# A graph network's edge list: GpSimd scatters 50 of 167 edge columns instead of 100, TensorE permutes 117 instead of 67

## The chip, the cores and the metric

The program runs on one core of one Trainium2 chip. The metric is the device time of one execution in microseconds (us). The kernel before took 2487.7 us (median of three runs, 2482.96 to 2495.9). The core has five instruction streams that meet only at semaphores: TensorE (PE, its weight loads PEld), VectorE (DVE), ScalarE (ACT), GpSimd (POOL) and SyncE (SP); SP, ACT and POOL also issue DMA transfers.

## What is computed

Four residual blocks run over 1250 rows of 1024 floats: a graph network, a mixture of experts, a relational graph network, a second mixture of experts. Only the start of the first block matters here:

```python
x = x + gnn(layernorm(x), edge_index, edge_weight, ...)
# gnn:
h   = sigmoid(x @ wenc.T + benc)
h2  = h @ conv_weight
msg = h2[src] * edge_weight[:, None]                 # 21250 edges
agg = segment_sum(msg, dst, num_segments=1250)
hout = agg + h @ lin_weight.T
```

To sum the messages the kernel wants the edges sorted by the tile of 128 rows that they point to. The sorted edge list is 128 lanes by 184 slots, and each entry has two numbers: a packed word (source, type, destination row) and the edge's weight.

## The kernel before, in words

The 21250 edges lie in 167 columns of 128 (`ET`). VectorE computes a lane and a slot for every edge (`sort`, and the lines after it), and then each column is put into the list in one of two ways.

- **Scattered columns** (the last `SCATTERED` of them, 100 before). GpSimd issues one indirect DMA a column (line 905): 128 records of 8 bytes go to their places in `list_dram`. When all have landed, SP loads that list back into `l_part` (lines 635 to 637).
- **Permuted columns** (the first `PERMUTED = ET - SCATTERED`, 67 before). VectorE makes a column's one-hot matrices in `room`, three operations (lines 2178 to 2180; tile `room`, read from the PSUM bank `pair` and from `U`), and raises `perm_ready`. TensorE multiplies them (line 1057) and sums all columns in one PSUM bank (`list_bank`), raising `perm_done` after each. `room` holds four columns, so VectorE's column t waits until TensorE has done column t - 4 (`perm_done >= t - 3`, line 2176).

At the end VectorE adds the two lists and unpacks the words (lines 2188 to 2198), raises `list_ready`, makes the first one-hot tiles (lines 2214 and 2215) and clears `agg` (line 2235).

TensorE does not give the permuted columns a time of their own. They are dealt out between the steps of two products (line 1079, `h`, 12 groups of 8 steps; line 1098, `h2`, 10 groups of 4 steps): from the third group of the encoder on, `next_column` issues one column after each step as long as there are any. So there are 80 places in the encoder and 40 in `h2`, and the assertion at line 1105 wants all columns gone by then. The first eight groups of the encoder are 512 columns wide, the last four 256. Two tiles of row transposes (line 1034) follow some of the groups.

ScalarE takes each finished group out of PSUM (line 1599 for `h`, line 1554 for copies), stores `h2` to memory (line 1612), and from there GpSimd gathers the source rows of the 184 slots (line 914). The gathers wait for the stored `h2` and for `list_ready`; TensorE's sums by slot (lines 1115 and 1116) and VectorE's additions into `agg` (line 2228) follow.

What sets the pace of GpSimd's writes before is this, with `written` the number of columns already written:

```python
if written >= 8 and written % 4 == 0:
    pool.wait_ge(perm_ready, written // 2 - 3)
pool.indirect_dma_start(list_dram, bass.IndirectOffsetOnAxis(ap=e_at[:, t:t + 1], axis=0),
                        e_rec[:, t, :], None).then_inc(scattered, 16)
```

Of the kernel before, what the change touches and what calls it, by code (L numbers as in the profile page):

```python
# [44 lines left out]
RING = 8  # L45
RING0 = 16
BATCH = 4
SCATTERED = 100
PAIRS = (N_EDGES + NT * (2 * P - 1)) // (2 * P)
SLOTS = 2 * PAIRS  # L50
RING1 = 7
# [46 lines left out]

PERMUTED = ET - SCATTERED

# [74 lines left out]
def build(nc, a, out):  # L175
    ctx = ExitStack()
    with ctx:
# [3 lines left out]
        def sem(name):  # L181
            return ctx.enter_context(nc.semaphore(name))
# [291 lines left out]
        perm_ready, perm_done = sem("perm_ready"), sem("perm_done")  # L474
# [127 lines left out]
        def _(sp):  # L602
# [31 lines left out]
            sp.dma_start(list_dram[0:P * SLOTS, :].rearrange("(p s) c -> p (s c)", s=SLOTS), room[:, 0, 0:2 * SLOTS]).then_inc(list_zero, 16)  # L634
            sp.wait_ge(scattered, 16 * SCATTERED)
            sp.wait_ge(t_full, T_LN1 + 2 * NT)
# [243 lines left out]
        def _(pool):  # L880
# [19 lines left out]
            pool.wait_ge(scatter_ready, 1)  # L900
            for t in range(ET - SCATTERED, ET):
                written = t - (ET - SCATTERED)
                if written >= 8 and written % 4 == 0:
                    pool.wait_ge(perm_ready, written // 2 - 3)
                pool.indirect_dma_start(list_dram, bass.IndirectOffsetOnAxis(ap=e_at[:, t:t + 1], axis=0),  # L905
                                        e_rec[:, t, :], None).then_inc(scattered, 16)

# [2003 lines left out]
```

## Time and profile before

| | |
|---|---|
| timed runs, median of three (range) | 2487.7 us (2482.96 to 2495.9) |
| profiled execution, span from first to last instruction | 2611.6 us |
| busy in the span: PE, DVE, ACT, POOL | 2363.0, 1623.0, 993.7, 885.2 us |
| the edge list's stretch: first permuted column to last | 46.6 to 207.8 us |
| last matmul of `h2` ends | 248.5 us |
| `scattered` writes, first to last issue | 47.4 to 188.0 us |
| first gather of `h2` rows | 252.1 us |

The profiled execution's own time is known only as its span; what lies around the span is not told. The span is 123.9 us longer than the median of the timed runs. Times in all views count from the first instruction of the span. In a view of instructions in order, the last bracket is the engine's idle time before an instruction and who ended it; "remote" there, and "another core or an unknown queue" in the chain, mean that no instruction of the profile was found that ended the wait, and "issue" that nothing the profile shows was waited for.

### The profile page before, as it was taken

How to read it: one execution, taken by the hardware profiler on the slowest of the kernel's cores; microseconds unless marked ns; L12 is line 12 of the kernel's file. 1: busy time of each engine (PE TensorE's matmuls, PEld its weight loads, DVE VectorE, ACT ScalarE, POOL GpSimd, SP SyncE). 2: the span in 40 equal slices, each digit the busy share in tenths (PEclk: the TensorE clock that was granted, in tenths of full speed). 3: DMA queues.
4: the chain of work that ended last, by engine and by line, in shares of the span. 5: the costliest groups of instructions: out<-in, count | busy, mean ns of one | idle time of the engine just before them, and what ended most of it. 6: DMA issues, size and time to landing. Idle time of an engine off the chain costs nothing.

```text
span 2611.6 us, 30845 instructions
## 1 busy us (share of the span) xinstructions
PE 2363.0 (90%) x10104; PEld 1779.6 (68%) x10104; DVE 1623.0 (62%) x2527; ACT 993.7 (38%) x1763; POOL 885.2 (34%) x843
## 2 busy tenths in 40 slices
PE   6578788897999979999999999999899898995998
PEld 3234233365787758877788888888777676874886
DVE  8243566756546447655455455457888889775665
ACT  4001122334334334312212212216788887544333
POOL 2651666600111215565520000014345563211543
PEclk9789899998999989999999999999999998997999
DMA  4002666623555447543533543537777786438884
GB/s 153 1 4 104 184 177 180 176 74 114 172 149 174 155 176 258 179 168 120 190 140 121 189 145 116 201 136 245 237 254 266 282 307 226 161 119 294 299 313 178
DMA packets 196050, 466.18 MB, mean 179 GB/s; under 512 B 29704, under 2 KB 30472, under 8 KB 195928
## 3 DMA queue, kind: packets, MB, share of 16 engines
q1 hardware_dynamic: 98248, 213.31, 23.5%
q0 software_dynamic: 64272, 190.20, 22.9%
q10 hardware_dynamic: 33408, 61.13, 6.2%
q8 instruction: 65, 1.06, 0.2%
q14 instruction: 57, 0.47, 0.1%
HBM read 364.20 MB, written 105.98 MB: 180 GB/s over the span
## 4 chain that ended last, share of the span: by engine, by line
PE 78%; DVE 9%; DMA 4%; issue 4%; another core or an unknown queue 3%; ACT 2%; DVEq 1%; POOL 0%; ACTq 0%; SPq 0%; POOLq 0%
PE pair L1377 8%; PE pair L1375 8%; PE pair L1376 8%; PE pair L1116 4%; PE pair L1393 3%; PE pair L1396 3%; PE pair L1413 2%; PE pair L1414 2%; PE pair L1415 2%; DVE U L2228 2%; PE pair L1098 2%; PE pair L1079 2%; PE pair L1261 2%; PE pair L1263 2%
## 5 line engine op out<-in xcount | busy, mean ns | idle before, releaser
L1554 ACT ACTIVATE sq_h<-quad 128x512 fp32r<-128x512 f32 x196 | 121.7, 632 | 461.7 <-PE pair L1377 411.3
L972 POOL DMA_INDIRECT rows_y<-y_rows,l_row x184 | 208.8, 1135 | 210.4 <-PE pair L1396 181.4
L1375 PE MATMUL pair<-sq_h,xh 128*128 128x512 f32 x700 | 273.6, 391 | 6.4 <-DVE sq_l L2549 4.6
L1376 PE MATMUL pair<-sq_h,xl 128*128 128x512 f32 x700 | 272.4, 389 | 0.0
L1377 PE MATMUL pair<-sq_l,xh 128*128 128x512 f32 x700 | 272.4, 389 | 0.0
L2637 DVE SCALAR_TENSOR_TENSOR low_y<-rows_y,l_inv,high_y 128x1024 fp32r<-128x1024 f32 x184 | 234.4, 1284 | 47.9 <-ACT high_y L1554 44.0
L914 POOL DMA_INDIRECT XT<-h_rows,l_src x184 | 177.5, 965 | 151.3 <-DMA h_rows<-OS 63.1
L1554 ACT ACTIVATE high_y<-rows_y,l_inv 128x1024 fp32r<-128x1024 f32 x184 | 210.5, 1144 | 41.7 <-PE pair L1396 26.5
L949 POOL DMA_INDIRECT inv_ring<-inv_count,at_ring x184 | 191.2, 1039 | 74.7 <-issue 56.2
L2549 DVE TENSOR_TENSOR sq_l<-quad,sq_h 128x512 fp32r<-128x512 f32 x196 | 131.1, 696 | 105.7 <-ACT sq_h L1554 83.8
L1116 PE MATMUL pair<-XT,XN 128*128 128x504 f32 x368 | 196.5, 669 | 0.0
L2228 DVE TENSOR_TENSOR U<-pair,U 128x512 f32 x184 | 127.0, 690 | 109.6 <-PE pair L1116 62.6
L1375 PEld LDWEIGHTS pair<-sq_h,xh 128*128 128x128 f32 x700 | 131.4, 188 | 38.1 <-DVE sq_l L2549 8.3
L963 POOL COPY X<-bias_u 128x1024 f32<-128x1024 f32 x10 | 10.7, 1123 | 418.9 <-PE pair L1377 418.9
L1377 PEld LDWEIGHTS pair<-sq_l,xh 128*128 128x128 f32 x700 | 131.4, 188 | 27.5
L1376 PEld LDWEIGHTS pair<-sq_h,xl 128*128 128x128 f32 x700 | 131.4, 188 | 26.6
L1393 PE MATMUL pair<-high_y,hot 128*128 128x512 f32 x368 | 117.7, 401 | 27.7 <-DVE low_y L2637 27.5
L1554 ACT ACTIVATE XN<-hot,l_w 128x128 f32<-128x128 bf16 x184 | 59.5, 389 | 214.0 <-DVE hot L2215 109.1
L1413 PE MATMUL pair<-wh,xh 128*128 128x512 f32 x320 | 126.4, 395 | 2.0 <-DVE wl L2692 1.9
L1414 PE MATMUL pair<-wh,xl 128*128 128x512 f32 x320 | 125.9, 393 | 0.0
L1415 PE MATMUL pair<-wl,xh 128*128 128x512 f32 x320 | 125.8, 393 | 0.0
L905 POOL DMA_INDIRECT list_rows<-e_rows x100 | 95.9, 959 | 86.5 <-DVEq L2170 40.8
(391 smaller groups left out, 5595.6 us busy)
## 6 DMA issues: line engine op xcount, KB each, us to landing
quad<-in_L_gnn_weight SPq DMA_DIRECT2D x28, 1024.0 KB
xh<-sum_parts SPq DMA_DIRECT2D x14, 1280.0 KB
xl<-sum_parts SPq DMA_DIRECT2D x14, 1280.0 KB
y_rows<-u ACTq DMA_DIRECT2D x70, 256.0 KB
tok_raw<-in_L_ffn_w SPq DMA_DIRECT2D x8, 2048.0 KB
tok_raw<-in_L_ffn_w SPq DMA_DIRECT2D x16, 1024.0 KB, 13.2
x_rows<-X SPq DMA_DIRECT2D x20, 512.0 KB, 6.4
pair<-pair_rows SPq DMA_DIRECT2D x18, 512.0 KB
```

What stands on the lines that cost most here:

```text
L949: pool.indirect_dma_start(inv_ring[:, k:k + 1], None, inv_rows, bass.IndirectOffsetOnAxis(ap=at_ring[:, 0, k:k + 1], axis=0)).then_inc(inv ...
L972: pool.indirect_dma_start(rows_y[s % RING1][:], None, y_rows, bass.IndirectOffsetOnAxis(ap=l_row8[:, s:s + 1], axis=0)).then_inc(y_in[s % ...
L1116: mm(sum_bank[s % 4][:, 0:EMBC], hot[:, s % RING, :], rows_h2[:, s % RING0, 0:EMBC], start=True, stop=True).then_inc(slot_summed, 1)
L1375: mm(o, high[:, k, :], sq_h[:, k, :], start=(k == 0), stop=False)
L1376: mm(o, low[:, k, :], sq_h[:, k, :], start=False, stop=False)
L1377: last = mm(o, high[:, k, :], sq_l[:, k, :], start=False, stop=(k == KE - 1))
L1393: mm(o[:, cols], hot_s, high[:, cols], start=first, stop=False)
L1413: mm(o, xh[:, m, k, :], wh[:, k, :], start=(k == 0), stop=False)
L1414: mm(o, xl[:, m, k, :], wh[:, k, :], start=False, stop=False)
L1554: return nc.scalar.activation(dst, src, func, **kw)
L2228: v.tensor_tensor(agg[:, bass.ds(t, 1), :], sum_bank[s % 4][:].rearrange("p (o n) -> p o n", o=1), agg[:, bass.ds(t, 1), :], ALU.add).then ...
L2637: v.scalar_tensor_tensor(low_y[s % RING1][:], rows_y[s % RING1][:], l_inv[:, s:s + 1], high_y[s % 3][:].bitcast(F32), ALU.mult, ALU.subtra ...
```

## The change

`SCATTERED` becomes 50, so `PERMUTED` becomes 117. GpSimd's write number `written` (from the fifth on) waits until VectorE has made `2 * written - 6` columns; before, every fourth write from the ninth on waited for `written // 2 - 3`.

```diff
-SCATTERED = 100
+SCATTERED = 50
...
-                if written >= 8 and written % 4 == 0:
-                    pool.wait_ge(perm_ready, written // 2 - 3)
+                if written >= 4:
+                    pool.wait_ge(perm_ready, 2 * written - 6)
                 pool.indirect_dma_start(list_dram, bass.IndirectOffsetOnAxis(ap=e_at[:, t:t + 1], axis=0),
                                         e_rec[:, t, :], None).then_inc(scattered, 16)
```

On TensorE, at the end of the encoder and in `h2`, where the 67 columns of before had run out (`XT,W` is the encoder's step, `room` a permuted column, `W,U` a step of `h2`, `hotr,hot` the first sum by slot), there stood:

```order
L1079 MATMUL pair<-XT,W 128x256
L1057 MATMUL pair<-room 128x368
L1079 MATMUL pair<-XT,W 128x256 x13
L1098 MATMUL pair<-W,U 128x512 x40
L1115 MATMUL pair<-hotr,hot_155 128x8
```

Now a column stands behind each of those 13 encoder steps and behind the first 37 of the 40 steps of `h2`; the program's order at the end of `h2` reads:

```order
L1098 MATMUL pair<-W,U 128x512
L1057 MATMUL pair<-room 128x368
L1098 MATMUL pair<-W,U 128x512 x3
L1115 MATMUL pair<-hotr,hot_155 128x8
L1116 MATMUL pair<-XT,XN 128x504
```

Fifty instructions of line 1057 have moved in, and nothing else on TensorE has moved.

On GpSimd, at the writes into the list (`list_rows<-e_rows`), the first rows before were:

```order
L897 MEMSET room 128x4096
L905 DMA list_rows<-e_rows 31728x2 [waits scatter_ready,list_zero]
L905 DMA list_rows<-e_rows 31728x2 x7
L905 DMA list_rows<-e_rows 31728x2 [waits perm_ready]
L905 DMA list_rows<-e_rows 31728x2 x3
L905 DMA list_rows<-e_rows 31728x2 [waits perm_ready]
```

and now all of them are:

```order
L897 MEMSET room 128x4096
L905 DMA list_rows<-e_rows 31728x2 [waits scatter_ready,list_zero]
L905 DMA list_rows<-e_rows 31728x2 x3
L905 DMA list_rows<-e_rows 31728x2 [waits perm_ready] x46
L914 DMA XT<-h_rows,l_src 128x512 [waits os_out2,os_out1,os_out3,os_out0,list_ready]
```

Four writes run free and the other 46 wait one by one for VectorE's columns. VectorE has 150 more operations (lines 2178 to 2180, 50 times), all ahead of line 2188; SP's order is the same.

## Rows read from the trace of the kernel before

**Rows 1.** The page: the span; the chain that ended last, by engine.
```profile
span 2611.6 us, 30845 instructions
PE 78%; DVE 9%; DMA 4%; issue 4%; another core or an unknown queue 3%; ACT 2%; DVEq 1%; POOL 0%; ACTq 0%; SPq 0%; POOLq 0%
```

**Rows 2.** The chain by line in 46:212, in 249:540 and in 1350:1750.
```profile
by line: another core or an unknown queue 31.5%; PE pair L1057 22.1%; PE pair L1079 21.9%; issue 11.5%; DVE room L2180 4.1%; DVE room L2179 4.1%; DVE room L2178 3.8%; PE pair L1034 1.1%
by line: PE pair L1116 36.8%; DVE U L2228 20.5%; another core or an unknown queue 10.9%; issue 8.2%; PE pair L1098 6.3%; DVE X L2246 3.0%; DVEq L2228 2.0%; DVE U L2242 1.6%; DVE hot L2215 1.5%; DMA XT<-h_rows,l_src 1.2%; DVE dec_l L2254 1.2
by line: PE pair L1375 33.4%; PE pair L1376 33.3%; PE pair L1377 33.3%
```

**Rows 3.** Timeline of VectorE: start us, us, instruction, idle before.
```profile
47.64 0.34 DVE L2178 TENSOR_SCALAR room<-pair,U 128x128 f32<-128x128 f32 x1
48.65 0.34 DVE L2178 TENSOR_SCALAR room<-pair,U 128x128 f32<-128x128 f32 x1
...
59.04 0.35 DVE L2178 TENSOR_SCALAR room<-pair,U 128x128 f32<-128x128 f32 x1 [0.37 <-PE pair L1057]
...
68.66 0.35 DVE L2178 TENSOR_SCALAR room<-pair,U 128x128 f32<-128x128 f32 x1 [8.51 <-remote]
```

**Rows 4.** Timeline of TensorE (one fp32 matmul shows as two instructions).
```profile
49.98 1.02 PE L1079 MATMUL pair<-XT,W 128*128 128x512 f32 x2
...
51.45 1.02 PE L1079 MATMUL pair<-XT,W 128*128 128x512 f32 x2
...
60.57 0.78 PE L1057 MATMUL pair<-room 128*128 128x368 f32 x2
...
118.86 1.04 PE L1034 MATMUL pair<-ident,XN 128*128 128x128 f32 x8
...
188.61 0.59 PE L1079 MATMUL pair<-XT,W 128*128 128x256 f32 x2
...
189.66 0.59 PE L1079 MATMUL pair<-XT,W 128*128 128x256 f32 x2
...
207.58 5.77 PE L1079 MATMUL pair<-XT,W 128*128 128x256 f32 x26
213.97 34.57 PE L1098 MATMUL pair<-W,U 128*128 128x512 f32 x80 [0.61 <-issue]
```

**Rows 5.** Timeline of ScalarE.
```profile
126.16 0.60 ACT L1554 ACTIVATE XT<-pair 128x512 f32<-128x512 f32 x1 [7.04 <-remote]
```

**Rows 6.** Timeline of GpSimd.
```profile
47.41 1.12 POOL L905 DMA_INDIRECT list_rows<-e_rows  x1 [40.77 <-DVEq L2170]
...
96.80 0.96 POOL L905 DMA_INDIRECT list_rows<-e_rows  x1 [0.30 <-issue]
105.03 0.96 POOL L905 DMA_INDIRECT list_rows<-e_rows  x1 [7.27 <-DVE room L2180]
...
188.04 0.95 POOL L905 DMA_INDIRECT list_rows<-e_rows  x1 [0.30 <-issue]
252.07 0.97 POOL L914 DMA_INDIRECT XT<-h_rows,l_src  x1 [63.07 <-DMA h_rows<-OS]
```

**Rows 7.** Chain of waits in order: start us, us, what.
```profile
46.21 0.87 PE pair L1034 x8
...
49.52 0.62 PE pair L1057 x2
```

**Rows 8.** SP's queue: the load of the scattered list.
```profile
190.16 0.32 SPq L637 DMA_DIRECT2D XN<-list_rows  x1
```

**Rows 9.** View of the tile `list_rows`: the same load, issue to landing.
```profile
DMA to landing us min/median/max: 3.0/3.0/3.0
```

**Rows 10.** VectorE: first and last list operation, the clearing of `agg`.
```profile
207.78 0.35 DVE L2188 TENSOR_TENSOR l_w<-pair,XN 128x184 f32<-128x184 f32 x1 [1.51 <-PE pair L1057]
...
210.84 0.35 DVE L2198 SCALAR_TENSOR_TENSOR l_inv_at<-l_tmp,l_rel 128x184 int32<-128x184 f32 x1
...
214.17 4.33 DVE L2235 MEMSET U<- 128x5120 f32 x1 [1.02 <-issue]
```

## The prediction

> **What bounds the kernel now.** I read three views in this order: the page for the whole, the chain of waits by line for the stretches around the change, then the timelines of the engines in one of them. The page's chain is TensorE for 78%, so TensorE's time is the kernel's time wherever TensorE has no wait; but 3% of the chain goes to "another core or an unknown queue" and 4% to "issue", although the program has one core [rows 1]. The chain by line tells where that time is. From 46 to 212 us, while GpSimd scatters its columns, 43.0% of 166 us (71.4 us) goes to these two names; from 249 to 540 us, while GpSimd gathers the 184 slots, 19.1% of 291 us (55.6 us); from 1350 to 1750 us, with nothing on GpSimd, none [rows 2]. The two stretches hold 127.0 us of it together.
>
> The timelines show what such a wait is. VectorE's column 12 may start when TensorE has done column 8. That matmul ended at 61.35 us (60.57 + 0.78) [rows 4], yet column 12 starts at 68.66, 7.3 us later, with "remote" as releaser [rows 3]. ScalarE has the same: the transposes of 118.86 us ended at 119.90 [rows 4], the copy that waits for them starts at 126.16 [rows 5]. So TensorE's signals arrive late, for two engines, after GpSimd's writes have run back to back for some 12 us; the first columns beside the same writes run 1.01 us apart without any loss (47.64 and 48.65) [rows 3].
>
> **Where the choice lies.** The profiled span is 2611.6 us [rows 1], the median of the timed runs 2487.7: the profiled execution has 123.9 us that the timed ones don't have. The late signals come to 127.0 us. No other time in the chain is as large and as unexplained, and I take the two for the same: the late signals belong to the execution with the profiler on, and the timed runs have few of them or none. The Trainium skill has a rule against this (Runtime: NRT & Kernel Launch, The ~15us preamble/postamble breakdown): the profile's total stands about 6.2 us over the runtime's time whatever the kernel, so the profiler would not slow the program. By that rule the waits would be the timed runs' own and the sum would be rival A's; the measured 123.9 us disagrees with it here.
>
> **The change part by part, without the late signals.**
>
> *TensorE, added.* A column is two instructions of line 1057, 0.62 us on the chain [rows 7]. It is not hidden in a step: a 512-wide encoder step with its column takes 1.47 us (49.98 to 51.45), a 256-wide one 1.05 us (188.61 to 189.66), a 256-wide one without a column 5.77 / 13 = 0.44 us, and a step of `h2` 34.57 / 40 = 0.86 us [rows 4]. Fifty more columns cost 50 x 0.62 = 31.0 us, all on TensorE.
>
> *The stretch added up.* After the transposes that end at 47.08 us [rows 7], before: 48 steps x 1.47 = 70.6, three pairs of transposes x 0.87 = 2.6, 19 x 1.05 = 20.0, 5.8 without columns, 0.6 and 34.6 for `h2`: its end would be 181.3 us. The trace has 248.5 (213.97 + 34.57) [rows 4], 67.2 us later; the chain's 71.4 is the same thing. Now: 70.6, 2.6, 32 x 1.05 = 33.6, 0.6, 34.6 and 37 x 0.62 = 22.9: 212.0 us.
>
> *VectorE.* 117 columns at 1.01 us [rows 3] are 118 us from 46.6 on, to 165 us at the earliest: less than TensorE needs, so VectorE follows TensorE and costs nothing. If that cover were gone, VectorE would be the bound at 1.01 against 1.05 us in the 256-wide steps, still not.
>
> *GpSimd, removed.* Writes come 1.27 us apart (40 from 47.41 to 96.80) [rows 6], so 50 fewer take 63 us off GpSimd. Without late signals that is worth nothing: 100 writes at this pace end near 173.7; SP's load follows 2.1 us after the last one's start [rows 6, 8], lands in 3.0 [rows 9], VectorE's list operations take 3.4 [rows 10]: list ready near 181. The gathers began 3.5 us after `h2`'s last matmul [rows 4, 6], here at 184.8, so the list was early by some 3 us. This is also the limit: had GpSimd been much slower than 1.27 us, its writes would have been on the path.
>
> *The new wait.* Write w waits for VectorE's column 2w - 6, and only later writes and then the gathers are queued behind it. The last needs 92 columns: 80 are done by 154 us, 12 more x 1.48 give 172 us, and TensorE works until 212. No cost.
>
> *The list's end, moved.* The last column now comes before the last three steps of `h2`, 2.6 us before its end, and the list operations take 3.4: ready 0.8 us after `h2`, and the gathers start 3.5 us after it. The clearing of `agg` ended 10.7 us after the first list operation [rows 10], so 8.1 us after `h2`, before the first sum can be added (first gather 3.5, its landing and two passes more). It hides; not hiding it would cost at most its own 4.3 us [rows 10], hence the upper end.
>
> The sum is +31 us: in timed runs 2487.7 + 31 = **2519 us**. Against the profiled execution's own span the sum has the other sign: with bursts of four writes at most and then one in two columns (2.9 us), I expect the late signals of this stretch to go, `h2` to end at 212 in place of 248.5, and a span near 2575.
>
> **The rivals.**
>
> *A: the late signals are the chip's, and the timed runs have them too (faster).* Mechanism: GpSimd's descriptor writing, back to back, holds up the signals to VectorE, and TensorE runs dry. The place is line 1057, whose matmuls wait for VectorE; price 248.5 - 212.0 = 36.5 us: 2451 us. It decides when over 46% (31 of 67.2 us) of the waits are in the timed runs. For it: the waits start after long bursts and end when GpSimd pauses (it paused 7.27 us before 105.03 [rows 6]). Against it: the 123.9 us must then be somewhere else, and no other stretch offers them. The Trainium skill has a mechanism for it (SBUF - State Buffer, SBUF: two separate sides): GpSimd and a VectorE operation in a two-port mode, or with two SBUF inputs, exclude each other for a whole instruction, and ScalarE and TensorE never wait so. By it VectorE would gain with every write that goes; but the trace has undisturbed columns beside the writes and a late ScalarE, so it is not this port.
>
> *B: the timed runs have a part of the waits (within 0.5%).* Between 28% and 64% of 67.2 us would put the time within 12 us of 2488. For it: the two sums, 127.0 and 123.9, need not be the same thing to the last microsecond, and VectorE's and TensorE's ring of four leaves little slack. Against: it needs another 20 to 40 us of profiler's time elsewhere.
>
> *C: GpSimd's writes are the bound in the timed runs.* If a write took 1.5 us there, the list would come 23 us later, and the change would pay 31 and get 20 back: 2499 us. Nothing in the profile shows such a write. I count it with B.
>
> **How the numbers follow.** About 0.5% (12 us) can be told from no change. Forecast, slower by 31 us: 0.67. A: 0.20. B and C, and a weak case of the forecast: 0.13. The forecast's own range is 2508 to 2525 (a tenth to a sixth of the waits real, or the clearing not hidden). The range that leaves out 2 in 10 reaches into A without its whole: 2458 to 2526.
>
> **What would show it.** In the profile of the changed kernel: 117 x 0.62 us of line 1057; VectorE's waits marked "remote" gone between 60 and 190 us; no pair of writes closer than 2.5 us after the fourth, but for catching up; `h2`'s last matmul near 212 us and the first gather 3.5 us later; the stretch from 249 to 540 shifted and unchanged. A shorter span together with a longer timed run would prove the forecast's reason. A timed run under 2475 us proves it wrong: then the late signals are the chip's. A last column later than 212 us with waits on line 1057 would say that the pacing does not do its work.

## The result, and the profile after

The changed kernel takes 2523.5 us in the median of 4 runs (2514.8 to 2525.0); the kernel before took 2488.7 (4 runs, 2483.0 to 2495.9). The ratio is 1.012, with a 95% interval of 1.0097 to 1.0142: slower by 34.8 us by the medians, 24 to 35 by the interval. The forecast was 2519, slower by 31.

The page of the changed kernel: the span, TensorE's busy time and the chain by engine.

```profile
span 2523.2 us, 31145 instructions
...
PE 2362.9 (94%) x10204; PEld 1791.0 (71%) x10204; DVE 1679.8 (67%) x2677; ACT 993.9 (39%) x1763; POOL 826.6 (33%) x793
...
PE 85%; DMA 5%; DVE 5%; issue 2%; ACT 2%; POOL 1%; DVEq 0%; ACTq 0%; SPq 0%; POOLq 0%
```

The execution shown took 2525.0 us, 1.8 more than its span. The kernel before had 123.9 us between its span [rows 1] and the median of its first three timed runs. The span fell by 88.4 us while the time rose by 34.8, and "another core or an unknown queue" has left the chain. So a subtraction of the two profiles would give the wrong sign. TensorE's busy time misleads too: 2362.9 us here and 2363.0 in the trace of before, although 50 columns have been added; a second profile of the kernel before (first experiment) has 2332.6.

The chain by line in 46:212 of the changed kernel, against the first line of [rows 2]:

```profile
by line: PE pair L1057 43.6%; PE pair L1079 35.2%; PE pair L1098 19.5%; PE pair L1034 2.1%
```

TensorE alone carries these 166 us, without a wait. Columns (line 1057) have 43.6% of it, 72.4 us.

TensorE's timeline at `h2`'s end and at the first sum (start, us, instruction, idle before and its releaser):

```profile
209.72 0.78 PE L1057 MATMUL pair<-room 128*128 128x368 f32 x2
210.34 1.02 PE L1098 MATMUL pair<-W,U 128*128 128x512 f32 x2
211.19 0.78 PE L1057 MATMUL pair<-room 128*128 128x368 f32 x2
211.81 2.74 PE L1098 MATMUL pair<-W,U 128*128 128x512 f32 x6
221.68 0.17 PE L1115 MATMUL pair<-hotr,hot 128*128 128x8 bf16 x1 [7.12 <-DMA XT<-h_rows,l_src]
```

The last column stands ahead of the last three steps of `h2`, as forecast. A step with its column takes 1.47 us (209.72 to 211.19), one without 0.86. `h2` ends at 214.6 (212.0 forecast).

GpSimd's timeline: the paced writes, the last write, the first gather (against [rows 6]).

```profile
57.33 0.96 POOL L905 DMA_INDIRECT list_rows<-e_rows  x1 [1.20 <-DVE room L2180]
60.28 0.96 POOL L905 DMA_INDIRECT list_rows<-e_rows  x1 [2.00 <-DVE room L2180]
63.23 0.96 POOL L905 DMA_INDIRECT list_rows<-e_rows  x1 [2.00 <-DVE room L2180]
...
170.57 0.96 POOL L905 DMA_INDIRECT list_rows<-e_rows  x1 [2.00 <-DVE room L2180]
218.08 0.98 POOL L914 DMA_INDIRECT XT<-h_rows,l_src  x1 [46.55 <-DMA h_rows<-OS]
```

The writes come 2.95 us apart, and the last one starts 47.5 us before the gather that is queued behind them, so the new wait costs nothing. That gather waits for `h2`'s store, not for the list.

VectorE's timeline: first and last list operation, the clearing of `agg`, the first sum added (against [rows 10]).

```profile
212.01 0.35 DVE L2188 TENSOR_TENSOR l_w<-pair,XN 128x184 f32<-128x184 f32 x1 [4.80 <-PE pair L1057]
...
215.07 0.35 DVE L2198 SCALAR_TENSOR_TENSOR l_inv_at<-l_tmp,l_rel 128x184 int32<-128x184 f32 x1
...
218.40 4.33 DVE L2235 MEMSET U<- 128x5120 f32 x1 [1.02 <-issue]
223.89 0.69 DVE L2228 TENSOR_TENSOR U<-pair,U 128x512 f32 x1 [1.17 <-PE pair L1116]
```

The list is ready 0.9 us after `h2`'s end (0.8 forecast), and the clearing ends 1.2 us before the first sum can be added: both hide, as forecast.

What the two profiles leave open is the baseline. Where does `h2` end in an undisturbed execution of the kernel before? And did the change take the late signals away, by its count or by its pacing, or was the first trace alone in having them?

### The profile page after: what moved, and what is told of

Its sections match the earlier page's. It is cut to its first block, busy times and chain, and to the rows that moved or that the text cites. A ratio compares the mean times of both kernels' runs of the same rounds, so it can differ in the third digit from the quotient of the medians.

```text
span 2523.2 us, 31145 instructions
## 1 busy us (share of the span) xinstructions
PE 2362.9 (94%) x10204; PEld 1791.0 (71%) x10204; DVE 1679.8 (67%) x2677; ACT 993.9 (39%) x1763; POOL 826.6 (33%) x793
## 4 chain that ended last, share of the span: by engine, by line
PE 85%; DMA 5%; DVE 5%; issue 2%; ACT 2%; POOL 1%; DVEq 0%; ACTq 0%; SPq 0%; POOLq 0%
PE pair L1375 9%; PE pair L1376 9%; PE pair L1377 9%; PE pair L1116 5%; PE pair L1393 3%; PE pair L1057 3%; PE pair L1079 3%; PE pair L1396 3%; PE pair L1098 3%; PE pair L1413 3%; PE pair L1414 3%; PE pair L1415 3%; PE pair L1261 2%; PE pair L1262 2%; PE pair L1263 2%
## 5 line engine op out<-in xcount | busy, mean ns | idle before, releaser
L972 POOL DMA_INDIRECT rows_y<-y_rows,l_row x184 | 200.4, 1089 | 213.5 <-PE pair L1396 187.9
L1116 PE MATMUL pair<-XT,XN 128*128 128x504 f32 x368 | 188.0, 636 | 0.0
L2228 DVE TENSOR_TENSOR U<-pair,U 128x512 f32 x184 | 127.0, 690 | 46.5 <-DVE U L2228 22.9
L1396 PE MATMUL pair<-low_y,hot 128*128 128x512 f32 x368 | 115.2, 394 | 0.0
## 6 DMA issues: line engine op xcount, KB each, us to landing
tok_raw<-in_L_ffn_w SPq DMA_DIRECT2D x16, 1024.0 KB, 14.9
```

The costliest lines, as they stand in the source:

```text
L972: pool.indirect_dma_start(rows_y[s % RING1][:], None, y_rows, bass.IndirectOffsetOnAxis(ap=l_row8[:, s:s + 1], axis=0)).then_inc(y_in[s % ...
L1116: mm(sum_bank[s % 4][:, 0:EMBC], hot[:, s % RING, :], rows_h2[:, s % RING0, 0:EMBC], start=True, stop=True).then_inc(slot_summed, 1)
L1396: done = mm(o[:, cols], hot_s, low[:, cols], start=False, stop=last)
```

## The experiments

The theory was the forecast's: 0.62 us of TensorE for each column that GpSimd doesn't write, nothing given back elsewhere, and late signals that the timed runs don't have. The main rival was its A: the late signals are the chip's own. Ratios are to the kernel before, run on the same chip: 2495.1 us in the median beside the first four experiments, 2493.8 beside the last four.

| run | written / permuted | pacing | us | ratio, 95% interval |
|---|---|---|---|---|
| the kernel before again | 100 / 67 | old | 2495.5 | 1.0002, 0.9990 to 1.0014 |
| fifty, old pacing | 50 / 117 | old | 2528.1 | 1.0141, 1.0116 to 1.0165 |
| hundred, no pacing | 100 / 67 | none | 2494.1 | 1.0004, 0.9988 to 1.0019 |
| seventy-five | 75 / 92 | old | 2509.9 | 1.0069, 1.0041 to 1.0097 |
| fifty blind columns | 100 / 67 + 50 blind | old | 2528.2 | 1.0131, 1.0103 to 1.0158 |
| hundred and twenty | 120 / 47 | none | 2520.6 | 1.0102, 1.0076 to 1.0128 |
| groups later, 104 | 104 / 63 | old | 2493.8 | 0.9996, 0.9982 to 1.0011 |
| the changed kernel again | 50 / 117 | new | 2527.2 | 1.0124, 1.0098 to 1.0150 |

**The kernel before again.** No edit. Expected:

> The kernel before, unchanged, once more: 100 columns written by GpSimd, the old pacing. Theory (the late signals of the one trace of before belong to that execution and not to the timed runs): the time stays near 2488 us (2483 to 2496), and if this run's own profiled execution has a span within 3 us of its time, the trace shows h2's last matmul near 181 to 186 us, no releaser named remote on VectorE between 60 and 190 us, and sums that end some 50 us earlier than in the first trace. If the profiler always disturbs this kernel, the span is again near 2611 us with some 120 us of late signals, and the timed runs again near 2488. Rival (the waits are the chip's, in the timed runs too): the time of an execution equals its span and TensorE stands some 67 us longer before h2's end in it.

Measured: this time its profiled execution took 2498.1 us with a span of 2496.3. The page's line on the engines, the chain by line in 46:212, and pieces of the chain at `h2`'s end:

```profile
PE 2332.6 (93%) x10104; PEld 1772.7 (71%) x10104; DVE 1623.7 (65%) x2527; ACT 994.4 (40%) x1763; POOL 883.6 (35%) x843
...
by line: PE pair L1079 35.2%; PE pair L1057 25.0%; PE pair L1098 22.9%; PE pair L1116 8.0%; DMA XT<-h_rows,l_src 5.1%; PE pair L1034 2.1%; issue 1.3%; DMA h_rows<-OS 1.2%; POOL XT L914 0.6%; ACT OS L1554 0.4%; PE pair L1115 0.1%; POOLq L910
...
169.63 14.61 PE pair L1098 x34
...
184.89 2.00 DMA h_rows<-OS
...
187.74 3.67 DMA XT<-h_rows,l_src
```

GpSimd's timeline of the same execution: the third and fourth write, the last, the first gather.

```profile
50.07 0.96 POOL L905 DMA_INDIRECT list_rows<-e_rows  x1 [0.31 <-issue]
51.34 0.96 POOL L905 DMA_INDIRECT list_rows<-e_rows  x1 [0.30 <-issue]
...
172.53 0.96 POOL L905 DMA_INDIRECT list_rows<-e_rows  x1 [0.30 <-issue]
187.74 0.97 POOL L914 DMA_INDIRECT XT<-h_rows,l_src  x1 [14.25 <-DMA h_rows<-OS]
```

And VectorE's first and last list operation in it:

```profile
178.09 0.35 DVE L2188 TENSOR_TENSOR l_w<-pair,XN 128x184 f32<-128x184 f32 x1 [37.72 <-DMA XN<-list_rows]
...
181.15 0.35 DVE L2198 SCALAR_TENSOR_TENSOR l_inv_at<-l_tmp,l_rel 128x184 int32<-128x184 f32 x1
```

The same 100 writes, back to back at 1.26 us on average (125.15 us for 99), and not one late signal. `h2` ends at 184.2 and not at 248.5 [rows 4]. The last sum by slot starts at 428.0 where the first trace has 531.5: 103.5 us earlier, not the 50 expected, since the waits among the gathers are gone too. The list is ready at 181.5, 2.7 us before `h2`'s end and 6.2 before the first gather, and the gather waits for `h2`'s store. Rival A falls: what the change could have removed isn't there. In this kernel and in every run of the experiments, time and span differ by 1.8 to 1.9 us, and of all the timed runs of the kernel before none is above 2502. The first profile caught one disturbed execution.

**Fifty columns, old pacing.** The count without the new rule:

```diff
-SCATTERED = 100
+SCATTERED = 50
```

> Half of the change: 50 columns written by GpSimd and 117 permuted, but the old pacing, so that the writes come back to back (1.25 to 1.27 us apart, all done some 64 us after the first). Theory: the count alone sets the time, 50 x 0.62 us: 2519 to 2524 us, no difference from the changed kernel that can be told. Rival (writes back to back hold up TensorE's signals in every execution, and the new pacing is what avoids it): some part of the first 64 us of writes is lost; at the rate of the first trace (67 us lost over 127 us of writes) 34 us, so about 2557 us.

Measured: +33 us. GpSimd's timeline in it (the second and third write, the last, the first gather):

```profile
48.85 0.96 POOL L905 DMA_INDIRECT list_rows<-e_rows  x1 [0.30 <-issue]
50.11 0.96 POOL L905 DMA_INDIRECT list_rows<-e_rows  x1 [0.31 <-issue]
...
109.46 0.96 POOL L905 DMA_INDIRECT list_rows<-e_rows  x1 [0.30 <-issue]
215.78 0.97 POOL L914 DMA_INDIRECT XT<-h_rows,l_src  x1 [105.36 <-DMA h_rows<-OS]
```

The last write starts at 109 us in place of 171 in the changed kernel, the first gather still waits for `h2`'s store, and the ratio can't be told from the changed kernel's (1.0120 and 1.0124). All of VectorE's waits for a column's place between 46 and 212 us, 31.5 us, end with line 1057, none with "remote": the rival falls. The count is the whole change, as far as the intervals tell; the pacing moves GpSimd's writes within time that it has to spare.

**A hundred, no pacing.**

```diff
-                if written >= 8 and written % 4 == 0:
-                    pool.wait_ge(perm_ready, written // 2 - 3)
```

> The kernel before with 100 columns written and no pacing at all: GpSimd never waits for VectorE. Theory: in timed runs GpSimd is never ahead by enough for the old waits to bind (a write takes 1.27 us, half a column of TensorE 0.74 us), so the time is that of before, 2483 to 2496 us. Rival (the old waits keep GpSimd off VectorE in timed runs): slower than before by over 12 us.

Measured: no difference from before, with the span again 1.8 us under the time. The pieces of its chain at `h2`'s end, where line 1096 is line 1098 of the others:

```profile
167.69 13.75 PE pair L1096 x32
...
182.09 3.07 DMA h_rows<-OS
...
186.01 0.97 POOL XT L912
```

`h2` ends at 181.4. The forecast's sum over the disturbed trace had put it at 181.3.

**Seventy-five.** `SCATTERED = 75`, old pacing.

> 75 columns written, 92 permuted, the old pacing: a point half way. Theory: a straight line in the number of columns on TensorE, 25 x 0.62 = 15.5 us over before: about 2504 us (by the measured difference of 34.8 us, 17.4 us and 2506). Rival C (GpSimd's 100 writes were on the path in timed runs and 75 are not): less than 10 us over before, under 2499 us. Rival of a knee on the other side (GpSimd and VectorE slow each other): over 2515 us.

Measured: +14.8 us for 25 columns (10 to 24 by the interval), so 0.59 us a column against 0.66 over all 50. The times alone leave room for a bend; the chain at `h2`'s end is sharper:

```profile
172.23 24.05 PE pair L1098 x56
```

`h2` ends at 196.3, against 181.4 (hundred, no pacing) and 211.7 (the changed kernel again): 14.9 us for the first 25 columns, 15.4 for the next. It is a straight line. Rival C, GpSimd's writes as the bound at 100, falls: by it these 25 columns would have cost under 10 us, and the gather of the kernel before again, which waits for `h2`'s store, would have waited for the list.

**Fifty blind columns.** TensorE's work of the change alone, with the number of writes and VectorE's columns of before. The blind results are overwritten by the first column:

```diff
                 pe.wait_ge(perm_ready, t + 1)
+                if first:
+                    for _ in range(50):
+                        mm(list_bank[:, 0:2 * SLOTS], perm_lane[:, k, :], perm_val[:, k, :], start=True, stop=True)
                 mm(list_bank[:, 0:2 * SLOTS], perm_lane[:, k, :], perm_val[:, k, :],
```

> The kernel before (100 columns written, 67 permuted, old pacing), with TensorE multiplying its first column 50 times more, each result overwritten: TensorE's 50 columns of the change without its fewer writes and without VectorE's 50 more columns. Theory (TensorE's columns are the whole cost, fewer writes give nothing back): 50 x 0.62 = 31.0 us over before, about 2526 us where before is 2495 on this chip, no difference from the changed kernel beyond 6 us; h2 ends near 212 to 215 us and the first gather starts 3.5 us later. Rival (part of the change's cost is VectorE's 50 columns or the list that ends with h2, or GpSimd's fewer writes pay part of it back): over 6 us away from the changed kernel run beside it.

Measured: +34.4 us; the changed kernel beside it +33.4. Pieces of its chain: the blind columns (line 1059 here), then `h2` (line 1101):

```profile
48.78 30.92 PE pair L1059 x100
...
178.51 34.59 PE pair L1101 x80
...
213.75 2.00 DMA h_rows<-OS
```

The 50 columns stand on the chain for 30.9 us, 0.62 each, and `h2` ends at 213.1. This kernel has neither VectorE's 50 more columns nor 50 fewer writes, and its time is that of the changed kernel: so the two together are worth nothing that can be told. That neither hides the other is read from the traces: with 100 writes and with 50 the first gather waits for `h2`'s store, and in the changed kernel VectorE's columns wait for TensorE's and not the other way (no wait of TensorE in 46:212).

**A hundred and twenty.** The other way: `SCATTERED = 120`, without the pacing.

> The other way: 120 columns written, 47 permuted, no pacing (the old rule would wait for more columns than there are). Theory (at 100 the list is ready some 3 to 6 us before it is needed, so GpSimd's 1.26 us per write is next): the last write starts at 47.4 + 119 x 1.26 = 197.5 us, the first gather 9.3 us later at 206.8 in place of 184.9 to 187.7: 19 to 22 us slower than before, about 2515 us. Rival (only TensorE's columns count): 20 x 0.62 = 12.4 us faster than before, about 2483 us.

Measured: +26.8 us (by the interval 19 to 32). Pieces of the chain from the last write on (lines are two lower here):

```profile
200.43 2.10 DMA list_rows<-e_rows
202.55 2.42 DMA XN<-list_rows
205.07 0.35 DVE l_w L2186
...
208.12 0.36 DVE l_inv_at L2196
208.80 4.07 DMA XT<-h_rows,l_src
```

Now the chain runs from GpSimd's last write through the load and the list operations to the first gather. TensorE's 12.4 us less are worth nothing, and the late list costs more than they would have brought. The last write came at 200.4 where 197.5 was expected, for GpSimd stood still for 3.0 us before the write at 192.9 and nothing in the profile ended that wait. The first gather came at 208.8 where 206.8 was expected, 21 to 23 us later than in the two profiles with 100 writes. That accounts for the profiled execution, 2516.5 us and the shortest of its four, 22.7 over before; what made the median 4 us longer wasn't traced. The kernel before thus stands close to the knee: fewer writes cost 0.62 us each on TensorE; more cost a write each on GpSimd, once the few us by which the list is early are used up.

**Groups later, 104 written.** A try to beat both kernels, by an earlier start of the writes:

```diff
-SCATTERED = 100
+SCATTERED = 104
...
-            slot_groups(l_tile[:], l_tmp[:], SLOTS, NT)
...
+            slot_groups(l_tile[:], l_tmp[:], SLOTS, NT)
             dve.wait_ge(perm_done, PERMUTED)
```

> A try to beat both: VectorE computes l_tile (slot_groups, 4.6 us, read only by the list operations) after its columns and not ahead of them, so that GpSimd's writes start near 42.7 us in place of 47.4, and 104 columns are written. Theory: the slack of the list and these 4.6 us pay for 4 more writes (each takes 1.26 of list time and takes 0.62 off h2's end, 1.88 together); TensorE has 4 columns fewer, 2.5 us: about 2492 us where before is 2495, which may not be told from it. Rival (VectorE's place was hidden and the list is late): the first gather starts over 2 us after h2's last store has landed, and the time is that of before or above.

Measured: 0.9996, not to be told from before. Its chain at `h2`'s end:

```profile
164.74 17.18 PE pair L1098 x40
...
182.57 3.44 DMA h_rows<-OS
```

The writes began at 42.7 us, as expected. `h2` ends at 181.9, 2.3 us earlier than in the kernel before again (2.5 expected). But `h2`'s store takes 3.4 us here in place of 2.0, and 1.4 us are given back at once (it took 3.1 in the run without pacing, so it varies by itself). The gain is real on `h2`'s end and less than the whole time can show.

**The changed kernel again.** No edit.

> The changed kernel once more, on the chip of these runs. Theory: 31 us over before (24 to 35 by the first comparison's interval), and a profiled execution without late signals again.

Measured: +33.4 us; the profiled execution took 2527.5 us with a span of 2525.7. Its chain at `h2`'s end:

```profile
209.14 2.59 PE pair L1098 x6
...
212.38 1.99 DMA h_rows<-OS
...
215.23 3.55 DMA XT<-h_rows,l_src
```

`h2` ends at 211.7 (212.0 forecast).

## Why the prediction was right, and where it was not

- **What bounds the stretch**: right. TensorE's own time from the transposes to `h2`'s end. The sum over the disturbed trace gave 181.3 for before and 212.0 for the change; undisturbed executions have 181.4 (hundred, no pacing) and 211.7 (the changed kernel again). Executions with a slow first encoder group (below) have 184.2 and 214.6. The difference is 30.3 both times, against 31.0. So the agreement to 0.1 us for before goes with a fast first group, which the trace behind the sum had too.
- **50 x 0.62 us**: right, and it is all of the cost. The blind columns show it without the rest of the change: 30.9 us on the chain.
- **Late signals not in the timed runs**: right. This was the choice that decided the sign, and the gap of 123.9 us between span and median was the evidence for it. That 127.0 and 123.9 lay so close was in part luck: the same trace also lost time to matmuls at a lower clock (last section). The Trainium skill (Runtime: NRT & Kernel Launch, The ~15us preamble/postamble breakdown) has the profile's total some 6.2 us above the runtime's time for every kernel. The span here is another quantity, from first to last instruction, so no run here tests the 6.2, and the forecast was not right to hold 123.9 against it: the 123.9 lie between the span of one execution and the times of others. Within one execution the span is 1.8 to 1.9 us below the device time in all of the experiments; so a gap of 123.9 was a sign of something amiss in that execution.
- **"The late signals belong to the execution with the profiler on"**: wrong as a rule on the profiler. Both later profiles of 100 back-to-back writes have none. It was that one execution, whatever had disturbed it. From this the second miss follows: **"a span near 2575" and "the stretch from 249 to 540 shifted and unchanged"**. The late signals of the gathers went as well as those of the writes, so the span came out at 2523.2. The step that failed is the one from **"bursts of four writes at most"** to signals that come in time: with unbroken bursts, at 50 and at 100 writes, they come in time too.
- **"End when GpSimd pauses"**, said for rival A: misread. VectorE's wait that ended at 68.66 [rows 3] ended amid writes that ran on to 96.80, and what ended the pause before 105.03 was VectorE's column [rows 6]: GpSimd paused because VectorE was late.
- **The proof named beforehand**, a shorter span with a longer time, occurred, but it is weaker than was said there: another undisturbed execution of the kernel before has a short span as well. The proof is that execution.
- **GpSimd's 50 writes worth nothing, the new wait free, the clearing hidden**: right, by the experiments with the old pacing and the blind columns, and by VectorE's rows above.
- **The list was early by some 3 us**: right in kind, too small in size. It was ready at 181 as forecast, but the forecast's 3 us count to the first gather, and that comes 6.2 us after the list in the kernel before again and 5.5 in the one without pacing, where `h2` ended later or its store took longer than the forecast had it. Twenty more writes put the list on the path.
- **31 against 33 to 35 us**: the medians of the four kernels with 50 more columns on TensorE are all 2 to 4 us above the sum, and each interval holds 31.0. The last sum starts 31.1 us later in the first profile of the changed kernel than in the kernel before again (428.0 to 459.1), and 31.5 later in its second than in the one without pacing (426.2 to 457.7). What follows the last sum takes 2063 to 2068 us in the undisturbed profiles with 100 or 104 writes and no blind columns, and 2064 to 2070 in those with 50 more columns. Where the other 2 to 4 us lie wasn't found: single executions of one kernel are 10 us apart.

## What to carry to other kernels

Before a trace's waits are priced, set its own span beside the timed runs: if they disagree by more than usual, take a second profile. Here the waits that no instruction of the trace explained belonged to that one execution, and the sum of the steps along the bounding engine was the better guide to the stretch. Work moved from an idle engine onto the engine that bounds costs its full price, and an idle engine given less to do pays nothing back as long as its result is early; what must be known is how early, here 5 to 6 us before the first gather. A balance between two such engines is found by steps to both sides, and here the slopes, 0.62 us of TensorE on the one and a write of 1.26 us on the other, leave a gain of no more than 2 or 3 us, by the sum; the one try for it could not be told from before.

## What the runs showed of the hardware that was not expected

The first encoder group takes 7.1 us in seven of the ten profiles and 9.2 to 9.3 in three, of the same program too. TensorE's timeline in the kernel before again, and in the one without pacing:

```profile
29.30 9.17 PE L1079 MATMUL pair<-XT,W 128*128 128x512 f32 x16 [0.78 <-ACT XT L1554]
```
```profile
28.48 7.10 PE L1077 MATMUL pair<-XT,W 128*128 128x512 f32 x16 [0.83 <-ACT XT L1552]
```

In the slow one the longest matmul of that line took 1193 ns against a median of 592, twice as long, as at 1.2 in place of 2.4 GHz; but the granted clock reads 1.00 in this stretch of both, so the profile doesn't tell the cause. All that follows is some 3 us later: 2.1 by the group, 0.8 by its later start. The changed kernel had the slow group in its first profile and the fast one (7.11 us) in its second: it has nothing to do with the change, and two profiles of this kernel can be compared in `h2`'s end only when it is set apart.

The disturbed execution of the kernel before stays unexplained. It lost time not to waits alone. TensorE's first column after the wait that ended at 68.66 [rows 3]:

```profile
69.81 1.54 PE L1057 MATMUL pair<-room 128*128 128x368 f32 x2 [3.17 <-issue]
```

The column took 1.54 us, against 0.78 at 60.57 [rows 4], as at 1.2 in place of 2.4 GHz, and from 66 to 74 us the granted clock was 0.79 where the kernel before again has 1.00: TensorE had run dry, and then worked slower. Over the whole span its busy time is 30.4 us more than in the kernel before again, for the same instructions; that the pages of before and after show the same is by chance. "Late signals" is the forecast's name for waits whose end no instruction explains; whether the signal came late or the waiting engine started late, the trace doesn't tell. GpSimd ran the same writes, 1.26 us apart as in the bursts here, in executions without such waits, and no run here brought the state back.
